# Routed tokens of a mixture of experts in units of 256, first product weight-stationary

### Which function is being tuned?

```python
xf = x.reshape(-1, d)                                   # 2048 x 256
h_shared = _gelu(xf @ shared_w1 + shared_b1) @ shared_w2 + shared_b2
routing = softmax(xf @ router_w + router_b)             # 8 experts
sel_w, sel_idx = top_k(routing, 2)
combine = ...                                           # weights of the two experts of each token
for e in range(8):
    h = _gelu(xf @ exp_w1[e] + exp_b1[e])               # 256 -> 1024
    y = h @ exp_w2[e] + exp_b2[e]                       # 1024 -> 256
    residual = residual + combine[:, e:e + 1] * y
out = h_shared + residual
```

### Which lines change?

The routed stage goes by units of 256 tokens, at least one for each expert, and each expert has its units padded to whole ones. The first product has the weights stationary and 256 tokens moving, so its output is already turned, with the hidden width on the partitions; the eight turns of activations per block are gone. The first bias is then one number for each partition: it is loaded once for all experts as rows, turned once by TensorE, and read as the bias operand of Gelu, which works in place in PSUM, and VectorE's addition of it is gone. Each unit finishes its second product before the first product of the next one, and loads, stores and the table of places go by units. ScalarE's loop, one for all blocks before, is now one for each expert.

```diff
@@ -82,7 +82,8 @@
     FLAST = FL - (FC - 1) * P
     E, _, FF = ew1.shape
     KF = FF // P
-    BLOCKS = (2 * TOK) // P + 2 * E
+    UP = 2 * P
+    UNITS = (2 * TOK) // UP + E
     HG = 4
     PAIRS = H // 2
     PR = 2 * DH
@@ -90,8 +91,8 @@
     HB = P // 2
 
 
-    CAP = TOK // P
-    SLOTS = E * CAP + 2
+    CAP = TOK // UP
+    SLOTS = 2 * (E * CAP + 1)
     slots = nc.dram_tensor("slots", [SLOTS * P, D], F32, kind="Internal").ap()
 
...
     reg = Region(nc, r1, r3)
     raw = reg.place("raw", [P, WN], F32)
     wts = reg.place("wts", [P, PLACES, 2, WN], F32R)
-    b1_all = reg.place("b1_all", [P, 2, FF], F32)
+    b1_rows = reg.place("b1_rows", [E * KF, P], F32)
+    b1_all = reg.place("b1_all", [P, E * KF], F32)
     b2_all = reg.place("b2_all", [P, 2, D], F32)
 
...
@@ -244,11 +246,10 @@
     hth = reg.place("hth", [P, KF, GN], F32R)
     reg = Region(nc, r3p, top)
     htl = reg.place("htl", [P, KF, GN], F32R)
-    xf_sb = reg.place("xf_sb", [P, D], F32)
-    fxh = reg.place("fxh", [P, DC, P], F32R)
-    fxl = reg.place("fxl", [P, DC, P], F32R)
-    hact = reg.place("hact", [P, FF], F32)
-    y_sb = reg.place("y_sb", [P, D], F32)
+    xf_sb = reg.place("xf_sb", [P, 2, D], F32)
+    fxh = reg.place("fxh", [P, DC, UP], F32R)
+    fxl = reg.place("fxl", [P, DC, UP], F32R)
+    y_sb = reg.place("y_sb", [P, 2, D], F32)
     e8 = [reg.place(f"e8_{i}", [P, NT, E], F32) for i in range(2)]
     p2 = [reg.place(f"p2_{i}", [P, NT, 2], F32) for i in range(2)]
...
@@ -425,37 +428,32 @@
             clear(t * E, E)
...
 
         def place_of(i):
-            return sp.value_load(table[0:1, bass.ds(i, 1)], min_val=0, max_val=SLOTS - 1)
-
-        def load_block(i):
+            return sp.value_load(table[0:1, bass.ds(i, 1)], min_val=0, max_val=E * CAP)
+
+        def load_unit(i):
             at = place_of(i)
-            sp.dma_start(xf_sb[:, :], slot_tiles[bass.ds(at, 1)].rearrange("t p d -> p (t d)")).then_inc(f_x, 16)
-
-        def store_block(i):
+            sp.dma_start(xf_sb[:, :, :], slot_units[bass.ds(at, 1)].rearrange("u p m d -> p (u m) d")).then_inc(f_x, 16)
+
+        def store_unit(i):
             at = place_of(i)
-            sp.dma_start(slot_tiles[bass.ds(at, 1)].rearrange("t p d -> p (t d)"), y_sb[:, :]).then_inc(f_st, 16)
-
-        load_block(0)
-        sp.wait_ge(f["xT"], C + 1)
-        load_block(1)
-        sp.wait_ge(f["xT"], C + 2)
-        load_block(2)
-        with sp.Fori(1, total) as i:
-            sp.wait_ge(f["xT"], C + i + 2)
-            load_block(i + 2)
-            sp.wait_ge(f["y"], C + i)
-            store_block(i - 1)
-        sp.wait_ge(f["y"], C + total)
-        store_block(total - 1)
+            sp.dma_start(slot_units[bass.ds(at, 1)].rearrange("u p m d -> p (u m) d"), y_sb[:, :, :]).then_inc(f_st, 16)
+
+        load_unit(0)
+        with sp.Fori(0, total) as i:
+            sp.wait_ge(f["xT"], C + i + 1)
+            load_unit(i + 1)
+            sp.wait_ge(f["y"], C + i * 2 + 2)
+            store_unit(i)
 
         for t in range(NT):
             sp.wait_ge(g_add, 2 * (t + 1))
...
@@ -666,8 +664,8 @@
         for e in range(E):
             place = 1 + e % 2
             if e >= 2:
-                gone = pool.value_load(ends[0:1, e - 2:e - 1], min_val=2, max_val=BLOCKS)
-                pool.wait_ge(f["up"], gone * 2 + C)
+                gone = pool.value_load(ends[0:1, e - 2:e - 1], min_val=e - 1, max_val=UNITS)
+                pool.wait_ge(f["up"], gone * 4 + C)
                 pass_waits(pool)
             pool.wait_ge(ld_raw_w1, 16 * (e + 1))
             split_half(place, 0, 2 * e + 1, w1_split)
@@ -675,17 +673,16 @@
                 pool.wait_ge(w1_split, e + 1)
                 load_half(e + 1, 0)
             if e >= 2:
-                pool.wait_ge(f["y"], gone + C)
+                pool.wait_ge(f["y"], gone * 2 + C)
                 pass_waits(pool)
-                pool.dma_start(b1_all[:, e % 2, :], eb1[e].rearrange("(o n) -> o n", o=1).broadcast_to([P, FF])).then_inc(ld_b_pool, 16)
-                pool.dma_start(b2_all[:, e % 2, :], eb2[e].rearrange("(o n) -> o n", o=1).broadcast_to([P, D])).then_inc(ld_b_pool, 16)
+                pool.dma_start(b2_all[:, e % 2, :], eb2[e].rearrange("(o n) -> o n", o=1).broadcast_to([P, D])).then_inc(ld_b_pool[e % 2], 16)
             pool.wait_ge(ld_raw_w2, 16 * (e + 1))
             split_half(place, 1, 2 * e + 2, w2_split)
             if e + 1 < E:
                 pool.wait_ge(w2_split, e + 1)
                 load_half(e + 1, 1)
 
-        total = pool.value_load(ends[0:1, E - 1:E], min_val=2 * E, max_val=BLOCKS)
+        total = pool.value_load(ends[0:1, E - 1:E], min_val=E, max_val=UNITS)
         pool.wait_ge(f_st, total * 16 + C)
         pass_waits(pool)
...
@@ -712,10 +709,8 @@
     cross_o = PQ[3][:, 1, 0:D]
     cross_l = PQ[3][:, 1, 512 - E:512]
     cross_x3 = PQ[1][:, 1, D:2 * D]
-    up = PQ[0]
-    down_t = PQ[1]
-    down_y = PQ[2][:, 0, 0:D]
-    ffn_x = PQ[2][:, 1, 0:D]
+    ffn_x = PQ[2][:, 1, :]
+    b1_ps = PQ[3][:, 1, 0:E * KF]
     pair_banks = (PQ[0][:, 0, :], PQ[0][:, 1, :], PQ[1][:, 0, :], PQ[1][:, 1, :])
     tile_banks = (PQ[2][:, 0, 0:D], PQ[3][:, 0, 0:D])
     group_x = PQ[2][:, 1, :]
@@ -1120,68 +1115,64 @@
...
         pe.matmul(total_ps, ones[:, :], cum[0][:, :], start=True, stop=True).then_inc(rt_pe, 1)
 
 
-        def routed_up(e):
+        def unit_up(e):
             place = 1 + e % 2
-            for n in range(2):
-                for ch in range(DC):
-                    at = ch * FF + n * 512
-                    last = split_product(pe, up[:, n, :], (fxh[:, ch, :], fxl[:, ch, :]),
-                                         [wts[:, place, part, at:at + 512] for part in range(2)], ch == 0, ch == 1)
+            for pair in range(4):
+                for k in range(2):
+                    for ch in range(DC):
+                        at = ch * FF + (2 * pair + k) * P
+                        last = split_product(pe, pair_banks[pair][:, k * UP:(k + 1) * UP],
+                                             [wts[:, place, part, at:at + P] for part in range(2)],
+                                             (fxh[:, ch, :], fxl[:, ch, :]), ch == 0, ch == 1)
                 last.then_inc(f["up"], 1)
 
-        def routed_transposes(i):
+        def unit_transposes(i):
             pe.wait_ge(f_x, i * 16 + 16)
             for ch in range(DC):
-                last = pe.transpose(ffn_x[:, ch * P:(ch + 1) * P], xf_sb[:, ch * P:(ch + 1) * P], ident[:, :])
+                for m in range(2):
+                    last = pe.transpose(ffn_x[:, ch * UP + m * P:ch * UP + (m + 1) * P], xf_sb[:, m, ch * P:(ch + 1) * P], ident[:, :])
             last.then_inc(f["xT"], 1)
 
-        def routed_down(e, i):
+        def unit_down(e, i):
             place = 1 + e % 2
-            pe.wait_ge(f["hl"], C + i * 2 + 2)
-            pe.wait_ge(f["y"], C + i)
+            pe.wait_ge(f["y"], C + i * 2)
             for k in range(KF):
+                if k % 2 == 0:
+                    pe.wait_ge(f["hl"], C + i * 4 + k // 2 + 1)
                 at = DC * FF + k * D
-                last = split_product(pe, down_y, (hth[:, k, 0:P], htl[:, k, 0:P]),
-                                     [wts[:, place, part, at:at + D] for part in range(2)], k == 0, k == KF - 1)
-            last.then_inc(f["dn"], 1)
-
-        def routed_turns(i):
-            for n in range(2):
-                pe.wait_ge(f["act"], C + i * 2 + n + 1)
-                for k in range(4):
-                    last = pe.transpose(down_t[:, n, k * P:(k + 1) * P], hact[:, (4 * n + k) * P:(4 * n + k + 1) * P], ident[:, :])
-                last.then_inc(f["hT"], 1)
+                for m in range(2):
+                    rows = slice(m * P, (m + 1) * P)
+                    last = split_product(pe, tile_banks[m], (hth[:, k, rows], htl[:, k, rows]),
+                                         [wts[:, place, part, at:at + D] for part in range(2)], k == 0, k == KF - 1)
+                    if k == KF - 1:
+                        last.then_inc(f["dn"], 1)
 
         group_down(0, (1,))
         for g in range(1, FRONT):
             group_up(g)
+            if g == 1:
+                pe.wait_ge(ld_b1, 16)
+                pe.wait_ge(rt, 6 * NT + 1)
+                pe.transpose(b1_ps, b1_rows[:, :], ident[0:E * KF, 0:E * KF]).then_inc(b1_turned, 1)
             group_transposes(g + 1)
             group_down(g)
 
         pe.wait_ge(rt_done, 1)
         pe.wait_ge(h["y"], GT * FRONT)
-        routed_transposes(0)
+        unit_transposes(0)
         begin = 0
         for e in range(E):
-            end = pe.value_load(ends[0:1, e:e + 1], min_val=2 * (e + 1), max_val=BLOCKS)
+            end = pe.value_load(ends[0:1, e:e + 1], min_val=e + 1, max_val=UNITS)
             pe.wait_ge(w1_split, e + 1)
-            pe.wait_ge(f["xl"], C + begin + 1)
-            routed_up(e)
-            routed_transposes(begin + 1)
-            if e:
```

(177 more changed lines are left out.)

### What did one profiled run look like?

How to read it: one execution, slowest core, us unless ns; L and a number is a source line. 1 busy time by engine, 2 the same in 40 slices (tenths; PEclk the granted TensorE clock), 3 DMA queues, 4 the chain that set the end, 5 groups by cost and what they waited for, 6 DMA issues and landing times.

```text
span 757.9 us, 17215 instructions
## 1 busy us (share of the span) xinstructions
PE 696.4 (92%) x5314; PEld 633.5 (84%) x5337; DVE 467.8 (62%) x1119; ACT 452.2 (60%) x1579; POOL 387.9 (51%) x396
## 2 busy tenths in 40 slices
PE   3997999899979989999888899999999999987888
PEld 3996878788758979999878799899999999987887
DVE  6666777676755778999845455455554455533644
ACT  2536878687886767777643555555555555543352
POOL 4123666566756547777739937974374000025430
PEclk9999999999999999999999999999999999999999
DMA  8548445355508960000322425554162111113320
GB/s 214 168 107 237 121 123 141 88 135 141 140 1 302 385 237 28 28 29 28 140 98 105 142 94 188 186 194 169 41 188 70 42 41 36 42 49 97 94 89 28
DMA packets 95632, 90.68 MB, mean 120 GB/s; under 512 B 32509, under 2 KB 87317, under 8 KB 95573
## 3 DMA queue, kind: packets, MB, share of 16 engines
q1 hardware_dynamic: 85253, 60.56, 26.5%
q0 software_dynamic: 8576, 29.10, 11.6%
q10 hardware_dynamic: 1744, 0.28, 0.2%
HBM read 53.35 MB, written 36.57 MB: 119 GB/s over the span
## 4 chain that ended last, share of the span: by engine, by line
PE 65%; DVE 12%; issue 7%; SPq 5%; POOL 5%; DMA 4%; ACT 2%; DVEq 0%; POOLq 0%; ACTq 0%
PE PQ L276 12%; PE PQ L277 12%; PE PQ L278 12%; SPq L419 4%; PE PQ L888 4%; PE PQ L1152 4%; PE PQ L876 3%; PE PQ L829 3%; PE PQ L904 2%; PE PQ L1087 2%; PE PQ L1089 2%; PE PQ L1088 2%; PE PQ L809 2%; DMA xq_sb<-in_L_xattn_w_q_dram 2%; POOL prob L555 2%
## 5 line engine op out<-in xcount | busy, mean ns | idle before, releaser
L276 PE MATMUL PQ<-wts,hth 128*128 128x256 f32 x424 | 124.8, 294 | 5.9 <-issue 3.9
L277 PE MATMUL PQ<-wts,hth 128*128 128x256 f32 x424 | 120.5, 284 | 2.1 <-issue 1.9
L278 PE MATMUL PQ<-wts,htl 128*128 128x256 f32 x424 | 119.4, 282 | 0.3 <-issue 0.3
L1463 DVE TENSOR_TENSOR htl<-PQ,hth 128x512 fp32r<-128x512 f32 x106 | 69.1, 687 | 54.2 <-ACT hth L1195 43.0
L555 POOL TENSOR_TENSOR prob<-prob,rden 128x512 f32<-128x512 f32 x64 | 67.1, 1048 | 54.8 <-DVE rden L1591 53.1
L1360 ACT ACTIVATE prob<-PQ,negm 128x77 f32<-128x77 f32 x240 | 74.5, 365 | 33.7 <-DVE negm L1759 31.2
L1274 ACT ACTIVATE prob<-PQ,negm 128x128 f32<-128x128 f32 x256 | 90.7, 384 | 6.1 <-DVE negm L1585 3.9
L1195 ACT ACTIVATE hth<-PQ 128x512 fp32r<-128x512 f32 x106 | 58.6, 598 | 49.7 <-PE PQ L1152 49.6
L276 PEld LDWEIGHTS PQ<-wts,hth 128*128 128x128 f32 x424 | 80.4, 190 | 7.0 <-issue 6.6
L1433 ACT ACT_TABLE_LOAD x37 | 47.5, 1283 | 62.0 <-DVE PQ L1920 62.0
L277 PEld LDWEIGHTS PQ<-wts,hth 128*128 128x128 f32 x424 | 80.9, 191 | 2.5 <-issue 2.5
(11 more groups left out here) (239 smaller groups left out, 2096.3 us busy)
## 6 DMA issues: line engine op xcount, KB each, us to landing
slots<-zeros SPq DMA_DIRECT2D x16, 1024.0 KB, 9.8
raw<-in_L_ffn_exp_w_dram POOLq DMA_DIRECT2D x16, 1024.0 KB, 5.9
Q<-turned_q SPq DMA_DIRECT2D x96, 64.0 KB, 2.3
K<-turned_k SPq DMA_DIRECT2D x48, 128.0 KB, 2.5
xf_sb<-slots SPq DMA_DIRECT2D x39, 128.0 KB, 2.1
slots<-y_sb SPq DMA_DIRECT2D x37, 128.0 KB, 1.7
turned_q<-flat_q SPq DMA_DIRECT2D x32, 128.0 KB, 2.4
turned_k<-flat_k SPq DMA_DIRECT2D x8, 512.0 KB, 3.1
```

Source lines behind the costliest of these rows:

```text
L276: pe.matmul(o, lh, rh, start=start, stop=False)
L277: pe.matmul(o, lh, rl, start=False, stop=False)
L278: return pe.matmul(o, ll, rh, start=False, stop=stop)
L1463: return dve.tensor_tensor(o, whole, high.bitcast(F32), ALU.subtract)
```

### What were the times without the change?

| | us |
|---|---|
| median of 3 runs | 765.38 (762.25 to 769.4) |
| the profiled execution | 759.69 |
| its span | 757.9 |
| PE busy | 696.4 (92%) |
| PEld busy | 633.5 (84%) |
| DVE busy | 467.8 (62%) |
| ACT busy | 452.2 (60%) |
| POOL busy | 387.9 (51%) |
| granted TensorE clock | 0.989 of full speed |

### What happened to the run time?

Change in run time: +1.3%.

The kernel after takes 771.49 us (median of 10 runs, 767.82 to 777.52) against 763.61 us before (10 runs, 757.58 to 769.41): ratio 1.0126, 95% interval 1.0085 to 1.0167. It is slower by 1.3% (by 1.0% if the two medians are divided), where faster by 1.6% was forecast. A run over 1.5% above the fastest of its kernel is left out of medians and ratios here; there is one, of 757.09 us, among the four runs of the kernel whose load stands ahead of the store. The profiled execution of the kernel after took 767.37 us, with a span of 765.6 us.

The account below looks back on a forecast made before the run. TensorE was taken to bound the 256 us routed stage. Units at 235 us, 3 for start and end and 6 of wait made 244 us; 765.4 minus 12 gave 753 us, range 743 to 767 in 8 of 10 cases.

Parts of the forecast that it names:

- the term for the wait on the load: Routed stage, SyncE's order: the next unit's load comes behind the last one's store, 0.3 us per unit, 6 us in all.
- The number of units: Routed stage: experts of 5, 2, 2, 4, 6, 2, 11, 5 blocks, padded, make 20 units.
- The pace of a unit: Routed stage: a unit takes 11.77 us, like an undisturbed shared group, against 13.46 us for two blocks.
- the sum without the wait: Routed stage: 20 units of 11.77 us make 235 us, plus 3 us for start and end.
- GpSimd's weight preparation: Routed stage, GpSimd: by its durations it keeps up with experts of a single unit.
- The table loads: Routed stage, ScalarE: one per loop pass, ahead of the first of four Gelu pairs, with slack for it.
- The rival with units of 14.7 us: Routed stage: starved engines make 20 units take 294 us, kernel about 803 us; chance 0.10 for slower by over 1%.

### Why was the prediction wrong?

**The main cause.** The kernel got slower because the change also moved the load of the next unit's tokens behind the store of the unit before it in SyncE's order. TensorE then waited for 18 of the loop's 20 loads, 17.7 us in all, and behind the four longest waits its matmuls ran at the 1.2 GHz level for about 3.3 us each, which cost 5.7 us more. With the load put ahead of the store again, and nothing else of the change undone, the routed stage took 240.00 us instead of 264.14 (256.00 before the change) and the kernel 748.48 us, 1.7% less than the kernel before (interval 1.0% to 2.5%). 17.7 + 5.7 = 23.4 us accounts for nearly all of the 24.1 us between the two stages.

**The step that failed** is the term for the wait on the load. The prediction saw that the load came behind the store, and put 0.3 us per unit on it, 6 us in all; it measured 24.1 us, four times that. The estimate had no sum of the closed cycle behind it, and no landing time beside the weight transfers. The kernel before shows most of the parts, in blocks of 128:

```profile
521.59 0.38 PE L1135 MATMUL PQ<-ident,xf_sb 128*128 128x128 f32 x2
...
522.81 0.34 SPq L441 DMA_DIRECT2D xf_sb<-slots  x1
...
524.97 0.42 DVE L1915 TENSOR_TENSOR y_sb<-PQ,b_all 128x256 f32<-128x256 f32 x1 [1.15 <-PE PQ L278]
...
526.23 0.36 SPq L445 DMA_DIRECT2D slots<-y_sb  x1
...
528.33 0.38 PE L1135 MATMUL PQ<-ident,xf_sb 128*128 128x128 f32 x2
```

The row addition ended 3.8 us after the turn and the store was issued 0.8 us later; the load, issued 1.2 us after the turn, had 5.5 us to land, and loads of this size took 2.1 us in the median. With the load behind the store, the kernel after measured for a unit of 256: 6.8 us from the turn to the end of its row additions, 0.8 to the issue of the store, 1.85 to that of the load, and 2.6 to the next turn. That is 12.0 us, just over the 11.77 of the work. With no slack, the landing time at its worst counts and not its median of 2.8 us: while weights of 1 MB were on their way, 5.5 and 6.6 us passed from the issue of a load to its turn. With most of that traffic left out and the order as it was, the stage took 248.05 us.

**The clock was left out.** The prediction had no term for it; the granted clock of the stage was 1.00 before. It fell to the 1.2 GHz level after waits of 2.28 to 3.72 us and did not after waits of 0.95 us and less. Each fall cost about 1.4 us (5.7 in four), so these waits cost 1.4 to 1.6 times their length. The Trainium skill, "TensorE: Matmul & The Clock Gate", section "What's actually happening", says that the low clock is the default state and activity releases it. The fall from matmul distances of 0.12 us to 0.21 us behind these waits agrees with it.

**The number of units was right.** It was read from idle times ahead of VectorE's row additions in the kernel before, seven of which differ from the rest at the last block of an expert; they gave experts of 5, 2, 2, 4, 6, 2, 11 and 5 blocks, so 20 units; 20 stores were made. Padding takes 20 x 256 = 5,120 rows where 37 x 128 = 4,736 were computed before.

**The pace of a unit was near.** 11.77 us was read from an undisturbed shared group with the same order of work, and 11.85 us was measured with the load ahead. So was the sum without the wait: 235 + 3 = 238 us forecast, 240.00 measured. GpSimd's weight preparation kept up, as forecast: in that run PE was busy for 237.92 of 240.00 us.

**The table loads came out another way.** The prediction had one table load of ScalarE in every pass, and slack for it. There were three in all, in the passes of the first expert, instead of 37 before (47.5 us of ScalarE's time). What went with it is that ScalarE's one loop became one for each expert; no run takes that edit alone. It did not move the time: with the load ahead of the store, passes with a table load took 11.85 us like those without.

**The rival with units of 14.7 us did not come about.** The prediction named as its way to slower that units run at the 14.7 us of shared groups beside the gathers, because of a longer loop body or contention of transfers. The loop body cost nothing: with the same body and the load ahead of the store, units follow at 11.85 us. Contention of transfers did cost time, but through the late load, and a unit took 13.2 us on average. Why those shared groups stall stays open. The chance of 0.10 for slower by over 1% was too low for a kernel whose one estimated term stood in a closed cycle with no slack.

**What the change gains without the late load.** The stage went from 256.00 to 240.00 us, and PE's busy time from 250.76 to 237.92, so most of the gain is TensorE's. Per 256 tokens it is 13.46 - 11.85 = 1.61 us, over 18.5 units 29.8 us; the padding of 1.5 units takes 17.8 of them back. That the turns dropped make the 1.61 us is argued and not shown, as no run has them alone. The bias addition that left DVE can have bought little, as TensorE was idle for only 5.2 us of the stage before.

### What carries over to other kernels?

When a change moves a load in an issuing engine's order, add up the closed cycle from the moment the buffer is free to the moment the next data is there, with every store and wait that stands between in that order; if it is near the work of one pass, count the landing time under the heaviest traffic of the stage. Issue a load as soon as its buffer is free, ahead of stores that wait for the end of the same pass; a single buffer was enough here. And look at the granted clock behind each long wait of TensorE: here each wait of 2.28 us and more had a stretch at the lower clock with it, which cost about 1.4 us in the kernel after.

### What did the runs show of the hardware?

- From the issue of a store to the issue of the next load on SyncE's queue passed 1.85 us in the quiet cycle (643.84 to 645.69) and 1.6 to 2.1 us in all; in the code a register load of the place in the table and the end of the loop stand between. In the kernel of blocks with the exchanged order, where the load follows the store within one pass, it was 1.28 us (704.46 to 705.74). In a loop that closes through a queue this counts like work.
- In the kernel after, a 256 KB load landed in 2.5 us at best, 2.8 us in the median and 6.6 us at worst, the last beside a transfer of 1 MB on GpSimd's queue; with little weight traffic the median was 2.6 us and the worst 3.5 us. The Trainium skill, "DMA: Bandwidth & Descriptors", section "Queues, rings and completion order", says that each DMA engine takes turns between the queues that have work, a packet at a time. That a small load slows beside a large one on another queue agrees with it; no run here shows the packets' turns themselves.
- With the order of load and store exchanged in the kernel of blocks, six stretches at the lower clock came up in its routed stage, one at each of the six waits of 2.45 to 3.15 us, and none at the waits of up to 1.74 us. The routed stage of the kernel before had none.
- ScalarE's table loads in the routed stage fell from 37 to 3 (1.28 us each) as its one loop with Gelu became one loop for each expert; the three lie in the passes of the first of these loops.
